# Interference stage: the last two chunks of a unit's input walked state by state

### What does this kernel compute?

```python
B, IN, HID, D, N, OUT = (4096, 2048, 2048, 512, 4, 512)   # B is 1024 in this call
...
R = jnp.einsum('bnd,ned->bne', attn_r, int_Wr) - jnp.einsum('bnd,ned->bne', attn_i, int_Wi)
I = jnp.einsum('bnd,ned->bne', attn_r, int_Wi) + jnp.einsum('bnd,ned->bne', attn_i, int_Wr)
Ri, Ii = (R[:, :, None, :], I[:, :, None, :])
Rj, Ij = (R[:, None, :, :], I[:, None, :, :])
phase = jnp.arctan2(Ii * Rj - Ri * Ij, Ri * Rj + Ii * Ij)
f = jnp.cos(phase) * strength[..., None]
sup_r = jnp.einsum('bijd,bjd->bd', f, R)
sup_i = jnp.einsum('bijd,bjd->bd', f, I)
norm = jnp.sqrt(jnp.sum(sup_r ** 2 + sup_i ** 2, axis=-1, keepdims=True) + 1e-08)
```

### Which lines change?

Only `by_chunk` changes. Chunks 0 and 1 are still walked chunk by chunk over all four states. For the rest of the unit the states are the outer loop: state 0 with chunks 2 and 3, state 1 with chunks 2 and 3, and so on. `part_done` is signalled after each state's last chunk and `chunk_used` after the last use of chunks 0, 1 and 2, as before.

```diff
+            BY_CHUNK = CHUNKS // 2
+
             def by_chunk(u, j):
 
                 pe.wait_ge(ri_out, 2 * u + 2)
-                for x in range(CHUNKS):
+                for x in range(BY_CHUNK):
                     pe.wait_ge(a_loaded[x], 16 * (u + 1))
                     for n in range(N):
+                        last = chunk_of_state(u, j, x, n)
+                    last.then_inc(chunk_used, 1)
+                for n in range(N):
+                    for x in range(BY_CHUNK, CHUNKS):
+                        if n == 0:
+                            pe.wait_ge(a_loaded[x], 16 * (u + 1))
                         last = chunk_of_state(u, j, x, n)
                         if x == CHUNKS - 1:
                             last.then_inc(part_done, 1)
```

### What did one profiled run look like?

How to read it: one execution, slowest core, us unless ns; L and a number is a source line. 1 busy time by engine, 2 the same in 40 slices (tenths; PEclk the granted TensorE clock), 3 DMA queues, 4 the chain that set the end, 5 groups by cost and what they waited for, 6 DMA issues and landing times. The chain is left out here.

```text
span 2953.9 us, 37961 instructions
## 1 busy us (share of the span) xinstructions
PE 2866.1 (97%) x14416; PEld 2320.3 (79%) x14416; DVE 1201.8 (41%) x1212; ACT 932.3 (32%) x1266; POOL 920.9 (31%) x634
## 2 busy tenths in 40 slices
PE   8999999999999999999989999999999999899897
PEld 6888888788888888877867777888878878678775
DVE  4232246643232302123212223333335539797835
ACT  2000011100122202111115656555543235555722
POOL 5555555575455454465632000000004100100000
PEclk9999999999999999999999999999999999999998
DMA  5222224432345424467761111111069855756311
GB/s 190 69 77 67 71 75 160 161 109 75 101 156 177 171 89 157 171 270 279 293 242 22 57 57 57 57 57 57 29 175 326 296 217 201 257 210 227 114 47 64
DMA packets 162158, 419.95 MB, mean 142 GB/s; under 512 B 16433, under 2 KB 54321, under 8 KB 145586
## 3 DMA queue, kind: packets, MB, share of 16 engines
q1 hardware_dynamic: 133314, 284.85, 29.5%
q10 hardware_dynamic: 24304, 121.65, 10.3%
q0 software_dynamic: 4480, 12.65, 1.3%
HBM read 277.52 MB, written 141.56 MB: 142 GB/s over the span
## 5 line engine op out<-in xcount | busy, mean ns | idle before, releaser
L419 PE MATMUL ps<-mov_hi,w_hi 128*128 128x512 f32 x2176 | 679.5, 394 | 20.3 <-DVE mov_lo L578 13.3
L419 PE MATMUL ps<-mov_lo,w_hi 128*128 128x512 f32 x2176 | 676.2, 392 | 0.0
L419 PE MATMUL ps<-mov_hi,w_lo 128*128 128x512 f32 x2176 | 674.4, 391 | 0.0
L395 POOL TENSOR_TENSOR w_hi<-w_stage,zeros 128x512 fp32r<-128x512 f32 x272 | 395.6, 1454 | 651.9 <-PE ps L419 394.7
L419 PEld LDWEIGHTS ps<-mov_hi,w_hi 128*128 128x128 f32 x2176 | 407.9, 188 | 115.3 <-issue 12.1
L419 PEld LDWEIGHTS ps<-mov_lo,w_hi 128*128 128x128 f32 x2176 | 409.2, 188 | 90.2
L419 PEld LDWEIGHTS ps<-mov_hi,w_lo 128*128 128x128 f32 x2176 | 409.0, 188 | 90.4
L398 POOL TENSOR_TENSOR w_lo<-w_stage,w_hi 128x512 fp32r<-128x512 f32 x272 | 441.7, 1624 | 21.3
L469 ACT ACTIVATE out_sb<-ps,bias_cols 128x1024 f32<-128x1024 f32 x68 | 75.9, 1117 | 1058.0 <-PE ps L419 1058.0
L1619 PE MATMUL ri_banks<-int_hi,a_parts 128*128 128x512 f32 x1024 | 328.8, 401 | 14.8 <-DMA a_parts<-attn_scratch 5.8
L1619 PEld LDWEIGHTS ri_banks<-int_hi,a_parts 128*128 128x128 f32 x1024 | 195.2, 191 | 66.0 <-DMA a_parts<-attn_scratch 8.1
(11 more groups left out here) (194 smaller groups left out, 3516.0 us busy)
## 6 DMA issues: line engine op xcount, KB each, us to landing
w_stage<-in_w_enc SPq DMA_DIRECT2D x272, 256.0 KB, 2.8
a_parts<-attn_scratch SPq DMA_DIRECT2D x64, 1024.0 KB, 4.8
u_scratch<-out_sb ACTq DMA_DIRECT2D x68, 512.0 KB, 2.6
later_scratch<-later ACTq DMA_DIRECT2D x33, 1024.0 KB, 7.8
attn_scratch<-attn_sb ACTq DMA_DIRECT2D x32, 1024.0 KB, 7.8
load_sb<-in_later SPq DMA_DIRECT2D x33, 512.0 KB, 7.1
load_sb<-u_scratch SPq DMA_DIRECT2D x32, 512.0 KB, 5.0
h_scratch<-load_sb ACTq DMA_DIRECT2D x32, 512.0 KB, 4.9
```

The costliest lines, as they stand in the source:

```text
L395: pool.tensor_tensor(w[0][:, q, :], w_stage[:, q, :], zeros[:], ALU.add) \
L419: last = pe.matmul(ps[:, j, half * HALF:(half + 1) * HALF], w[wp][:, q, kk * P:(kk + 1) * P], mov[mp][:, k, half * HALF:(half + 1) * HALF] ...
```

### What were the times without the change?

| what | value |
|---|---|
| time, median of 3 runs | 2962.43 us (2961.12 to 2966.92) |
| the profiled execution's own time | 2955.71 us |
| its span in the profile | 2953.9 us |
| PE busy in the span | 2866.1 us, 97% |
| VectorE (DVE), ScalarE (ACT), GpSimd (POOL) busy | 1201.8, 932.3, 920.9 us |
| interference matmuls of line 1619 | 1,536, from 2376.3 to 2757.0 us |
| chunk loads `a_parts<-attn_scratch` | 64 of 1024.0 KB, landing after 4.8 us |

### Faster or slower?

Run time stayed within half a per cent, up by 0.19%.

| | before | after |
|---|---|---|
| time, median of 12 runs | 2959.34 us (2956.63 to 2966.92) | 2964.81 us (2963.11 to 2971.4) |
| ratio to before | | 1.0019, 95% interval 1.001 to 1.0028 |
| the profiled execution | 2955.71 us, span 2953.9 us | 2963.58 us, span 2961.7 us |

The changed kernel is slower by 0.19% (0.1% to 0.28%), 5.6 us with an interval of 3.0 to 8.3. The middle of that interval is just inside the band of 0.2%, and it is more than the forecast 2.0 us. The profiled execution of the kernel before, 2955.71 us, was quicker than every one of its timed runs, whose lowest is 2956.63 us; that of the changed kernel lies near its median. So the 7.8 us between the two spans overstate the difference.

The account below looks back on a forecast made before the run. The prediction took TensorE to bound the loop units, busy for 24.00 of 24.00 us. It summed 0.8 + 1.2 = 2.0 us of added time and forecast 2964.4 us, between 2960.0 and 2969.5.

Parts of the forecast that it names:

- the band of 0.2%: Whole kernel: time within 0.2% of before, chance 0.91; faster by more 0.03, slower by more 0.06.
- the forecast 2.0 us: Whole kernel: predicted added time, 0.8 us at unit 7 plus 1.2 us at the small store.
- TensorE sets the pace in the loops, and the loads still come in time there: Loop units: TensorE busy 24.00 of 24.00 us; loads land after 4.8 us in the median, in time.
- The strongest way to be clearly slower: Loop units: paired loads interfere, chunk 3 lands after 12.6 us; 1 us in some 13 units gives 2975 us.
- Banks of states 0 and 1 completed earlier bring nothing: Loop units: banks complete about 2.8 us earlier, no gain, since ScalarE still needs states 2 and 3.
- Unit 7, which goes state by state, waits 0.8 us more: Unit 7: chunk 2 lands later and chunk 3 behind it, delayed by sharing; 0.8 us more wait.
- The store at the end of unit 13 lands 1.2 us later, and that is on the path: Small store ScalarE waits for: chunk 2 also in flight, estimated 1.2 us more.
- The last unit's longer wait for its chunks is absorbed: Last unit: loses about as much as unit 7, absorbed by PE's later 1.73 us wait for a scaled tile.

### Why the direction was right and the size was not

The main cause of the 5.6 us is that chunk 2 of a unit's input is used until 90 of a unit's 96 matmuls are done instead of 72, so its load goes out 1.4 us before the unit's end and shares the DMA engines with chunk 3 and a small store. Two spots feel it: unit 7, which goes state by state and wants its chunks early, and the store at the end of unit 13, for which ScalarE waits. With the old order of the matmuls and nothing but that load held back, the kernel was slower too, by a ratio of 1.0037 (1.0023 to 1.0051). With the old order in units 6, 11 and 13, so that chunk 2 was loaded early at both spots, and the new order in the ten others, the time was that of before: 2958.93 against 2958.47 us, ratio 1.0000 (0.9991 to 1.0009).

- *TensorE sets the pace in the loops, and the loads still come in time there.* Right. Five units took 112.63 us before and 112.64 us after, with no wait in them. The strongest way to be clearly slower, that chunk 3 would land later than the 12.6 us after which a loop unit wants it, did not come: the slowest landing inside the loops was 9.0 us.
- *Banks of states 0 and 1 completed earlier bring nothing.* Right as far as the time goes: the stretch of five units kept its length, and ten units left in the new order changed nothing.
- *Unit 7, which goes state by state, waits 0.8 us more.* Right in the mechanism, too small in size. This is the first mis-sized term. The wait rose from 1.22 us to 2.88 us in the changed kernel's trace, and to 3.49 and 4.29 us in the two other traces with a late load. The forecast had given 0.8 us to the sharing; chunk 3 landed after 7.15 us (7.75 and 8.5 in the other two) where 5.2 us is the rule, so sharing costs 1.9 to 3.3 us. Over units 7 and 8 together the loss was 2.9 us, in the mean of three traces with a late load against two with an early one that had lost as much to the clock.
- *Not in the forecast: the clock.* In two of the three traces with the longer wait the granted clock fell right behind it (to 0.54 and 0.50 in windows of 2 us), to the lower of its two levels, 1.2 instead of 2.4 GHz, and the 78 matmuls that follow took about 20.0 us instead of 18.48 us. In these two, however, 60 matmuls of unit 8 took 14.28 us, where they took 16.20 us in the changed kernel's trace and 15.76 and 15.97 us in the two variants with an early load at unit 7. So each of the five lost 1.5 to 1.9 us once against the trace of the kernel before, with a late load or an early one; the 1.9 us by which the changed kernel's trace is longer there is not shown to come from the change.
- *The store at the end of unit 13 lands 1.2 us later, and that is on the path.* Right in the mechanism, too small again: 1.95 us in the changed kernel's trace (5.64 to 7.59 us), 8.01 and 9.02 us in two others. Up to the post layer the loss was 2.7 us in the mean. With units 11 and 13 walked in the old order it was 5.58 us, and with them the whole stretch to the post layer was back at 111.83 us against 111.72.
- *The last unit's longer wait for its chunks is absorbed.* Right. It waited 2.14 us instead of 0.69 us. Where the store was quick and these waits were still long (0.72 and 2.60 us), the turns no longer waited, and the post layer began as early as before.

What was mis-sized is thus the sum 0.8 + 1.2 = 2.0 us. Both terms were estimates near 1 us without a working; the traces have 2.9 us and 2.7 us in their place. The forecast's own rows pointed higher: with a start of 1.4 us and a landing after 4.8 us, chunk 2 still has 3.4 us to go when chunk 3 is issued. The windows of the changed kernel show what happens: the engines idle for 4 us (DMA share 0.00), and then two chunks and a store pass through at 299 to 406 GB/s, with no gap left for the last of them. That the predicted 2964.4 us lies so close to the measured median of 2964.81 us is luck: the 2962.43 us from which it was counted was the median of three runs, and that of twelve was 2959.34 us. A start 3.1 us too high made up for an effect 3.6 us too small.

The Trainium skill, "DMA: Bandwidth & Descriptors", section "Where 436 GB/s comes from", gives the ports into SBUF 435 GB/s as their ceiling. The longest full stretch of the kernel before agrees: from 2561 to 2579 us the engines moved 395 GB/s at a DMA share of 1.02. Single windows of 2 us read up to 448 GB/s at a share of 1.12, a reading above full that is too short a stretch to speak against the ceiling. The Trainium skill, "TensorE: Matmul & The Clock Gate", section "What's actually happening", says that the number of matmuls at the lower clock varies from run to run of one kernel. No kernel was traced twice here, so that is not shown; it would fit that the same 60 matmuls of unit 8 took 14.28 us in three kernels and 15.76 to 16.20 us in three, among them kernels with an early and with a late load on either side.

Left open: why the kernel with only the load held back was slower by a ratio of 1.0037 and not 1.0019. The quotient of its median and that of before is 1.0030. Its five runs reach from 2965.01 to 2974.5 us, the intervals overlap, and the trace is of its quickest run.

### What carries over to other kernels?

A new loop order moves the point at which an input's place comes free, and a buffer that is refilled from it feels that before the engine does. Read when each buffer is last used in the new order, and what else its load will meet on the DMA engines there; then look for consumers without slack, at the seams between loops and at small stores that an engine waits for. In the loops, where a chunk was wanted 12.6 us after its load went out and landed in at most 9.0 us, the move cost nothing, and at two seams it cost about 3 us each.

A single trace is one execution. Here the trace of before was of an unusually quick one, and a loss of 1.9 us that seemed to come with the change stood in two variants without it. Compare the same stretch in several traces before you give its length to the change.

### What did the runs show of the hardware?

- A store of 256 KB, issued 0.4 us after a load of 1,024 KB, was waited for for 5.6 to 5.7 us; with a second such load issued 1.4 us ahead of both it was 7.6 to 9.0 us. The extra is up to 3.4 us although the second load had a start of 1.8 us on the store.
- After two waits of 0.77 and 3.52 us and after two of 1.34 and 2.15 us, each pair split by 6 matmuls, the granted clock fell to half; after 0.84 and 2.04 us it did not. It fell once TensorE had begun to work again: with the first of these pairs the work resumed at 2549.62 us, and the clock was 1.00 up to 2550 us, 0.68 in the next 2 us and 0.50 in the 2 us behind them.
- Of six traces of one stretch, the 60 matmuls behind unit 8's last chunk took 14.28 us in three and 15.76 to 16.20 us in three. Early and late loads stand on both sides; the two traces whose clock had already fallen in unit 7 are among the quick ones.
